# Gathers of embedding rows released in fours instead of one by one

## What was changed

The waits of the gathers on `u_ready` are replaced by a table. From the 21st gather of the first chunk on, every fourth gather waits for a set number of units, counted from the start of the kernel; the three behind it have no wait on `u_ready`. An entry of 0 means no wait. All else is left as it was.

```diff
+PACE = [[0, 0, 0, 0, 0, 0, 0, 0, 0, 0, 0, 0, 0, 0, 0, 0, 0, 0, 0, 0, 2, 0, 0, 0, 5, 0, 0, 0, 9, 0, 0, 0],
+        [12, 0, 0, 0, 16, 0, 0, 0, 20, 0, 0, 0, 24, 0, 0, 0, 29, 0, 0, 0, 32, 0, 0, 0, 35, 0, 0, 0, 39, 0, 0, 0],
+        [43, 0, 0, 0, 46, 0, 0, 0, 51, 0, 0, 0, 53, 0, 0, 0, 57, 0, 0, 0, 60, 0, 0, 0, 64, 0, 0, 0, 66, 0, 0, 0],
+        [70, 0, 0, 0, 73, 0, 0, 0, 78, 0, 0, 0, 79, 0, 0, 0, 84, 0, 0, 0, 87, 0, 0, 0, 91, 0, 0, 0, 94, 0, 0, 0]]
+assert all(PACE[_c][_x] <= (_c + 1) * NU for _c in range(BCH) for _x in range(FIELDS))
...
             for c in range(BCH):
                 for x in range(FIELDS):
-                    if c:
-
-                        pool.wait_ge(u_ready, (c - 1) * NU + min(x + 1, NU))
+                    if PACE[c][x]:
+                        pool.wait_ge(u_ready, PACE[c][x])
                     if c >= EC and x == 0:
 
                         pool.wait_ge(mult_done, (c - EC + 1) * NU)
```

## The program it belongs to

```python
e = jnp.stack([tbl_0[ids[:, 0]], ..., tbl_31[ids[:, 31]]], axis=1)     # 512 x 32 x 64
p, q = e[:, ids_x, :], e[:, ids_y, :]                                  # 496 pairs
pw = jnp.einsum('bpi,pij->bpj', p, w)
z = jnp.einsum('bpj,bpj->bp', pw, q)
h = jnp.concatenate([z, dense_ctx], axis=1)
h = jnp.maximum(h @ W_top1 + b_top1, 0.0)
h = jnp.maximum(h @ W_top2 + b_top2, 0.0)
y = h @ W_top3
```

## The kernel as it stood

| | |
|---|---|
| Time before, median of 3 runs | 262.31 us (260.94 to 262.58) |
| Profiled execution, its own time | 261.73 us |
| Its span | 259.9 us |
| PE, DVE, ACT, POOL busy | 78%, 64%, 63%, 58% |

### One profiled run, no edit

How to read it: one execution, slowest core, us unless ns; L and a number is a source line. 1 busy time by engine, 2 the same in 40 slices (tenths; PEclk the granted TensorE clock), 3 DMA queues, 4 the chain that set the end, 5 groups by cost and what they waited for, 6 DMA issues and landing times.

```text
span 259.9 us, 6230 instructions
## 1 busy us (share of the span) xinstructions
PE 203.9 (78%) x2120; PEld 138.0 (53%) x2120; DVE 167.4 (64%) x152; ACT 162.5 (63%) x1245; POOL 150.0 (58%) x186
## 2 busy tenths in 40 slices
PE   0243040299979786898899999999998899999986
PEld 0032020256544464666288477747754765686855
DVE  0001100137868675888979878987969799879841
ACT  1100000006899357686899678899799399988902
POOL 4777777125657565555654665455555863888400
PEclk9998555559999999999999999999999999999999
DMA  6776672801111111111111111111011100000000
GB/s 208 250 255 202 193 250 85 328 9 20 25 20 29 20 23 21 24 20 23 21 23 20 23 21 23 24 21 23 16 23 23 23 0 4 0 3 3 3 3 0
DMA packets 6433, 14.96 MB, mean 58 GB/s; under 512 B 2689, under 2 KB 2945, under 8 KB 5378
## 3 DMA queue, kind: packets, MB, share of 16 engines
q1 hardware_dynamic: 2306, 10.36, 11.2%
q0 software_dynamic: 4096, 4.20, 8.6%
HBM read 14.55 MB, written 0.00 MB: 56 GB/s over the span
## 4 chain that ended last, share of the span: by engine, by line
PE 66%; issue 14%; ACT 7%; DVE 6%; POOL 3%; DMA 2%; another core or an unknown queue 1%; DVEq 0%; ACTq 0%
PE pu L585 22%; PE pu L577 17%; PE pz L599 9%; ACT turned L378 6%; PE pt L605 5%; PE pt L545 4%; PE pu L570 4%; POOL emb L341 3%; DVE turned L475 3%; DVE prod L484 2%; PE pt L613 2%; PE pu L605 1%; DMA emb<-in_tbl,idx 1%; DMA idx<-in_ids 1%
## 5 line engine op out<-in xcount | busy, mean ns | idle before, releaser
L341 POOL DMA_INDIRECT emb<-in_tbl,idx x128 | 120.8, 944 | 84.0 <-issue 24.1
L378 ACT ACTIVATE turned<-turned 128x64 f32<-128x64 f32 x592 | 141.9, 245 | 2.1 <-issue 2.1
L484 DVE TENSOR_TENSOR prod<-pu,eT 128x1024 f32<-128x1024 f32 x60 | 71.8, 1220 | 69.1 <-remote 34.7
L378 ACT ACTIVATION_READ_ACCUMULATOR turned<-turned 128x1 f32 x592 | 113.3, 191 | 1.6 <-issue 1.6
L585 PE MATMUL pu<-eT,ws 64*128 64x128 f32 x960 | 70.9, 292 | 29.9 <-issue 26.8
L585 PEld LDWEIGHTS pu<-eT,ws 64*128 64x128 f32 x960 | 63.8, 200 | 46.7 <-issue 44.6
L475 DVE TENSOR_TENSOR turned<-pu,emb 128x1024 f32<-128x1024 f32 x64 | 75.5, 1217 | 13.2 <-PE pu L577 8.2
L360 ACT COPY eT<-pt 128x128 f32<-128x128 f32 (+2 forms) x31 | 11.5, 371 | 71.3 <-issue 27.6
L577 PE MATMUL pu<-ws,eT 64*128 64x512 f32 x208 | 54.5, 623 | 1.4 <-DVE turned L475 0.6
L599 PE MATMUL pz<-prod,select 128*32 128x256 f32 x480 | 35.1, 393 | 3.2 <-DVE prod L484 1.5
L327 POOL TENSOR_TENSOR turned<-turned 128x512 f32<-128x512 f32 (+4 forms) x45 | 27.3, 607 | 8.6 <-DVE turned L475 5.7
(11 more groups left out here) (34 smaller groups left out, 32.9 us busy)
## 6 DMA issues: line engine op xcount, KB each, us to landing
ws<-in_w SPq DMA_DIRECT2D x7, 1024.0 KB, 5.2
emb<-in_tbl,idx POOLq DMA_INDIRECT x128, 2.4
w1s<-in_w SPq DMA_DIRECT2D x1, 1024.0 KB
ws<-in_w SPq DMA_DIRECT2D x1, 768.0 KB
zT<-in_dense SPq DMA_DIRECT2D x1, 512.0 KB
w2s<-in_w SPq DMA_DIRECT2D x1, 512.0 KB
idx<-in_ids SPq DMA_DIRECT2D x1, 64.0 KB, 1.9
identity<-in_ident SPq DMA_DIRECT2D x1, 64.0 KB, 2.4
```

The lines of the kernel that those rows point to most:

```text
L341: nc.gpsimd.indirect_dma_start(out=emb[:, c % EC, x, :], out_offset=None, in_=tables[x], in_offset=bass.IndirectOffsetOnAxis(ap=idx[:, c, ...
L378: i = nc.scalar.activation(t, t, ACT.Copy, accum_out=zB[:, b // NT % 2, column(b) + v:column(b) + v + 1])
L484: nc.vector.tensor_tensor(p.rearrange("p x s b -> p x (s b)"), u.rearrange("p x s b -> p x (s b)"), e, ALU.mult).then_inc(mult_done, 1)
```

## Expected

The prediction took PE to bound the kernel once it runs, after an early stall. From 262.3 us it took off 8 for the shorter stall and added 3 for the 2 MB: about 257 us, between 249 and 267.

## Measured

The edit cost 8.0% of the run time.

The changed kernel takes 285.53 us as a median of 10 runs (280.32 to 287.27), the kernel before 261.65 us beside it (260.26 to 264.44). The ratio is 1.080, with a 95% interval of 1.075 to 1.086: 8% slower. It compares only the fast executions of each kernel, since some executions of the same kernel run over 1.5% slower than its fastest; the two medians alone would give 1.091. The profiled execution took 285.27 us, its span is 283.5 us.

The account below looks back on a forecast made before the run.

Parts of the forecast that it names:

- The early stall ends when the matrices are in, 8 us sooner: Stall a third in: ends when embedding-product weights are in, about 42 us instead of 49.97, taking 8 us off.
- Gathers in fours cost nothing in the steady part, since each pair is in before its transpose: Steady part: gathers in fours, 0.94 us each, 0.30 us between, some ten units later, still arrive in time; no charge.
- The layer weights hold PE up for about 3 us: While PE runs: the 2 MB now arriving, a burst of about 5 us, may hold instructions up; 3 us charged.
- The last row sums on GpSimd have slack: At the end: the last four gathers delay row sums about 4.5 us, against 5.70 us of waiting; costs nothing.
- The slower case that I named: Early stall does not depend on this traffic, stays until 50 us; the 2 MB then stop PE for 5 us: 267 us.

## Review

### Why the prediction was wrong

I forecast 257 us, 2% faster, and the time became 285.5 us, 8% slower. The main cause: released in groups of four, the later chunks' indirect gathers follow each other with 0.30 us between them, and towards the end of a group PE starts only about half as many matmuls (5.6 in a microsecond instead of 10.7 near its start), at the end of two groups in a row next to none. DVE then waits for its units, and the clock falls. With the three later rows of the table alone the kernel took 293.0 us. With releases as late or later but the groups largely dissolved it took 263.0 us instead of 285.5. With the gathers of the later chunks replaced by plain loads of equal size, in the same groups of four and from the same engine, it took 227.7 us; from the fifth unit on, which both multiply at 42.7 us, that is 184.1 us instead of 240.7.

- "The early stall ends when the matrices are in, 8 us sooner": right in direction, too small. The fifth unit was multiplied at 42.76 us instead of 56.75, a gain of 14.0 us. The reason was half right, as far as the timelines show: the stall goes with the unbroken run of gathers (4.3 to 45.1 us in the kernel before), which the new waits cut. I had put it down to data traffic as a whole. DVE went on 4.8 us after the last of 33 gathers in the kernel before and 4.4 us after the last of 31 where only the later chunks were changed; after 23 gathers, with no layer weights under way, it still took 2.7 to 3.1 us, and in the changed kernel, after 19, 1.8 us. The layer weights, which ran at 321 GB/s while PE worked, left PE busy 4.00 of 4.00 us. No run made the first chunk's own gathers plain, so this part is read and not tested.
- "Gathers in fours cost nothing in the steady part, since each pair is in before its transpose": this is the step that failed. The pairs were in time, and behind the start no transpose waited for one. But behind the fifth unit the same matmuls took 240.7 us instead of 203.2: 22.4 us of idle PE, and 15.2 us of longer matmuls, because the granted clock, 1.00 before, averaged 0.92 with these pauses (PE was busy for 30.9 us at the lower level, 1.2 GHz, which accounts for 15.5). I had read the early stall as due to traffic and did not carry it over to the 0.94 us gathers with 0.30 us between them, which look exactly alike in both places.
- "The layer weights hold PE up for about 3 us": not shown as a term of its own, and not the cause of the loss. With plain loads in place of the later gathers the weights came at the same time while PE ran, and the kernel took 227.7 us. With the first chunk's waits as before, so that the weights came in the early stall, the kernel took 293.0 us; its stretch behind the fifth unit was 4.4 us shorter than with the whole change (236.3 us against 240.7), so that something like the 3 us may be in it, but the changed kernel's own executions lie 7 us apart.
- "The last row sums on GpSimd have slack": right. The wait before the third of them shrank from 5.70 to 3.46 us and stayed a wait.
- The slower case that I named, 267 us, had the wrong mechanism (the weights stop PE once) and a fifth of the size (5 us instead of 24).

The gain can be had in part without the loss. With the first row kept and the later gathers spread evenly over the units, the kernel took 253.8 us against 258.4 of the kernel before on the same chip. With the first row and the old waits behind it, it took 261.5 us, as much as before: gathers that had become due while earlier ones were held back ran 15 in a row, and PE made 35 matmuls in 20 us.

### What to carry to other kernels

Space indirect gathers out while TensorE works: four in a row slowed it here, and eight or fifteen nearly stopped it. Mostly one to three at a time was better but not free: behind the fifth unit the kernel before took 203.2 us, with plain loads 184.0. Holding a queue back at one place makes its later entries due all at once, so count the longest run behind a new wait, not only the deadline of each entry. When several engines wait together with "remote" or "issue" as releaser, look for the one engine that keeps working: in both stalls of this kernel it was GpSimd with its gathers.

### What the runs showed of the hardware

- Beside a run of 15 indirect gathers (0.94 us each, 0.30 us between) TensorE fell to one matmul in about 1.5 us. In groups of four it slowed from the fourth microsecond on. It was not alone: ACT had pauses of up to 0.53 us between instructions that wait for nothing the profile shows. In the kernel before, DVE took a unit only at 49.97 us whose last recorded matmul had ended at 34.07. DVE's and ACT's own instructions kept their length.
- The hold outlasts the gathers, and roughly by more the longer the run: DVE's next instruction came 1.1 to 1.6 us after the end of the first groups of four of the changed kernel, 1.9 to 2.0 us after eight (79.76 to 81.74 us), 3.1 after fifteen, 4.4 after 31 and 4.8 after 33. After 19 it was anything from 0.9 to 3.1 us.
- Plain loads of the same 32 KB from the same engine, through the same queue and in the same packets, had no such effect: 227.7 us against 285.5. Why the indirect form differs stays open. Two things differ beside the instruction (0.94 against 0.54 us): it reads an index tile, and its rows lie scattered in the tables. Neither was tried alone. Nothing points to the fetching of instructions: of the changed kernel's instruction transfers of 16 KB (queue q8; that it is PE's is inferred from its 0.28 MB) none starts between the ones at 67.2 and 86.3 us, around the stall at 76 to 81 us, nor any before 42.0 us, while PE stood still.
- The Trainium skill, page "SBUF — State Buffer", section "SBUF: two separate sides", has it that a DMA and a compute instruction cannot slow each other, and that PE never waits for a port. The plain loads agree (PE busy 50.00 of 50 us beside them); beside indirect gathers PE did slow down (17 matmuls in 5 us), so the sentence on ports is no promise that PE keeps its pace beside them. Whether a port has any part in it no run shows.
- The Trainium skill, page "DMA: Bandwidth & Descriptors", section "SWDGE vs HWDGE vs iDMA", puts direct and indirect transfers from GpSimd on one software path. The trace agrees as far as the queue goes: 4096 packets and 4.20 MB in `software_dynamic` for both kernels. The queue's name therefore does not tell whether PE will suffer.
